# Four conv chunks of the next image made between two phases, with turned loops and one activation table

## The chip, the core and the metric

The kernel runs on one core of one Trainium2 chip. TensorE multiplies matrices, VectorE (DVE in the rows), ScalarE (ACT) and GpSimd (POOL) work on tiles in on-chip memory of 128 partitions (SBUF), SyncE (SP) only issues transfers, and 16 DMA engines carry them. ScalarE issues transfers too, in its own instruction order. TensorE writes to PSUM, eight banks of 512 f32 columns. Each engine runs its instructions in order and waits on semaphores that others raise; a transfer raises one when it has landed. The metric is the device time of one execution in microseconds, lower is better.

## What is computed

16 images of 64 channels and 224 x 224 points in f32 go through two layers:

```
x = x + conv3x3(gn(x), masked weights) + bias        # layer 0
y = gn(x)                                            # layer 1
y1 = depthwise 1x31, then 31x1, on channels 0..15 of y
x = x + gelu(w1 @ concat(y1, y[16:]) + b1)
```

gn is a group norm over 2 channels and all points. So each image needs its statistics before its conv, and the statistics of the conv's whole result before its second layer.

## The kernel before

**Tiling.** A partition holds one channel of one half of the image (2 x 64 = 128). The 112 rows of a half make CH = 28 chunks of BL = 4 rows; a chunk is a tile of 128 x 896 f32, 448 KB, which is loaded and stored as two halves of 224 KB, half 0 by SyncE and half 1 by ScalarE. The result of layer 0 of one image stays in SBUF as `x1`; the next image's conv overwrites it chunk by chunk.

**Per chunk c of the conv of image m.** `load_x` brings it into one of XS = 7 buffers `xt`. ScalarE's `norm` writes the normalized chunk as f16 (`zh`) and f32 (`z32`), GpSimd's `rest` writes the remainder `zl` = z32 - zh. TensorE's `conv_chunk` is three `conv_part`s (thirds), one for each kernel row, 36 matmuls each; the third q = 2 needs chunk c+1 normalized. VectorE's `conv_out` adds the two PSUM banks to `xt` into `x1` (three instructions), then `x1_stats` takes statistics. The conv uses banks 0 to 3 in two pairs, so chunk c needs chunk c-2 evacuated. SyncE's `save` writes the first 16 channels of x1 to DRAM (`s_x1_split`).

**Per chunk j of the mixing of image n.** SyncE's `load_d` brings the filtered channels from DRAM over the first 16 channels of x1 (2 x 56 KB), TensorE's `mix_chunk` multiplies into banks 4 and 5 (one pair for all images but the last, which has two), ScalarE's `gelu` reads it in three instructions, SyncE's `restore` (L240) brings the unfiltered channels back (2 x 56 KB), VectorE's `add` sums into the result buffer and raises `sum_done`, and `store` writes it out. There are four result buffers.

**Stages.** `images` orders them on every engine: `phase(n)` mixes image n and makes the conv of image m = n+1, chunk by chunk interleaved, and takes the input statistics of image n+2 (`chunk_stats`, `load_stats`, 448 KB per chunk). Conv chunk 0 of the image after is made at the end of the phase. `between(n)` finishes the statistics of x1, makes conv chunk 1 meanwhile, and filters the 16 channels (the planes stage): `load_plane` from DRAM, ScalarE's plane norm (L487), TensorE's `vertical(c)` (L687, L689 with planes), ScalarE's turn (L493), TensorE's `horizontal(c)` (with pa), VectorE's `plane_out(c)` (L932), ScalarE's `store_plane(c)` to DRAM. Between them VectorE takes input statistics, of chunks 0 to 11 in the plane loop and of 12 to 15 behind it. SyncE waits at the end (L361) until all planes are stored and then issues `load_d` for chunks 0 to 4.

**Loops.** On all engines a hardware loop over n holds `between(n)` and then `phase(n)`; its jump back falls between a phase and the next between. The first phase and the last images stand outside.

**Order around the change.** It is written by hand in the functions below. In a phase, ScalarE's round j is: norm of chunk j+3, `load_x` of j+6, `load_stats`, `store` of j-1, `gelu(j+1)`. SyncE's round j is: `restore(j+2)`, `store(j)`, `load_d(j+5)`, `load_x(j+6)`, `load_stats`, and every other round `save`. TensorE makes mixes 0, 1 and 2 first, and then in round j conv chunk j+2 and mix j+3.

## Time and profile before

| | us |
|---|---|
| median of 3 runs | 3985.02 |
| the runs | 3984.33, 3985.02, 4000.13 |
| the profiled execution | 4005.54, its span 4003.7 |

| engine | busy us | share of the span |
|---|---|---|
| TensorE matmul | 3392.0 | 85% |
| VectorE | 2864.5 | 72% |
| ScalarE | 2189.9 | 55% |
| GpSimd | 883.3 | 22% |
| DMA | 892.68 MB | mean 223 GB/s |

The profile is one execution. It gives busy time for each engine, groups of equal instructions with their mean time, the timeline with idle time ahead of an instruction and what ended it, and, for any stretch, busy time, TensorE's granted clock (1.0 is 2.4 GHz, 0.50 is 1.2 GHz) and the busy share of the DMA engines, which can read a little above 1. Matmuls overlap in the records, so a row that merges several has its own length, and starts are the better measure.

### The profile page before, as it was taken

What the parts mean: (1) busy time and instruction counts of PE and PEld (TensorE: products, weight loads), DVE (VectorE), ACT (ScalarE), POOL (GpSimd) and SP (SyncE); (2) the same over time, 40 slices, a digit from 0 to 9 for tenths busy, and PEclk for the clock granted to TensorE, in tenths of its full rate; (3) what the DMA queues carried; (4) which work ended last, traced back from release to release, by engine and by line L of the source; (5) the groups of instructions that cost most, each with busy time, mean ns of one, the idle gap of its engine ahead of it and who ended that gap; (6) DMA issues with size and microseconds to landing.
All of it is one profiled execution on the core that took longest, in us unless ns stands there. A gap on an engine that the chain in (4) does not pass through costs nothing.

```text
span 4003.7 us, 151857 instructions
## 1 busy us (share of the span) xinstructions
PE 3392.0 (85%) x60162; PEld 2480.8 (62%) x60162; DVE 2864.5 (72%) x4489; ACT 2189.9 (55%) x2845; POOL 883.3 (22%) x484
## 2 busy tenths in 40 slices
PE   1897969889798897969889798897979979799994
PEld 1675657657576565756657576565766656577670
DVE  5667858678586876858678586886858778585763
ACT  1335646466464655646556464655636556465655
POOL 0221313123131321303123031221303213131310
PEclk9998989999899998989989899898989999899995
DMA  9958788787888879888787888878888798886767
GB/s 218 226 130 239 222 223 247 204 252 215 224 242 228 240 215 243 226 216 245 212 243 217 222 241 222 241 212 231 239 220 239 212 250 223 223 248 192 206 173 199
DMA packets 422870, 892.68 MB, mean 223 GB/s; under 512 B 89412, under 2 KB 213444, under 8 KB 422084
## 3 DMA queue, kind: packets, MB, share of 16 engines
q1 hardware_dynamic: 256644, 532.41, 50.3%
q10 hardware_dynamic: 165440, 349.67, 30.8%
q8 instruction: 508, 8.32, 0.9%
q14 instruction: 278, 2.28, 0.2%
HBM read 569.77 MB, written 311.95 MB: 220 GB/s over the span
## 4 chain that ended last, share of the span: by engine, by line
PE 48%; DMA 20%; SPq 14%; issue 8%; DVE 5%; ACT 3%; ACTq 1%; POOL 0%; DVEq 0%; POOLq 0%
PE ps L586 36%; PE ps L614 7%; DMA planes<-s_x_split 5%; DMA s_dw_out<-work 5%; DMA x<-s_x_split 5%; SPq L240 3%; DMA gt<-in_x 3%; SPq L231 3%; PE ps L687 2%; PE ps L689 2%; SPq L225 2%; DMA x<-s_dw_out 2%; SPq L205 2%; SPq L216 2%; SPq L211 1%
## 5 line engine op out<-in xcount | busy, mean ns | idle before, releaser
L586 PE MATMUL ps<-zh,wt 64*64 64x448 f16 (+1 forms) x34560 | 1871.4, 344 | 46.5 <-DVE x L853 22.5
L586 PEld LDWEIGHTS ps<-zh,wt 64*64 64x64 f16 x34560 | 1220.2, 109 | 584.6 <-issue 265.6
L383 POOL TENSOR_TENSOR zl<-z,zh 128x896 f16<-128x896 f32 x448 | 866.2, 1933 | 2760.0 <-ACT z L417 2740.2
L586 PE MATMUL ps<-zl,wt 64*64 64x448 f16 (+1 forms) x17280 | 1087.9, 340 | 4.3 <-issue 4.3
L414 ACT ACTIVATE zh<-xt,v 128x896 f16<-128x896 f32 x448 | 509.3, 1137 | 464.9 <-PE ps L586 198.0
L586 PEld LDWEIGHTS ps<-zl,wt 64*64 64x64 f16 x17280 | 640.2, 108 | 193.1 <-issue 17.9
L614 PE MATMUL ps<-x,w1n 64*64 64x448 f32 x3584 | 491.6, 611 | 280.0 <-DMA x<-s_dw_out 161.9
L853 DVE SCALAR_TENSOR_TENSOR x<-ps,v,xt 64x448 f32<-64x448 f32 x896 | 612.2, 683 | 13.4
L842 DVE SCALAR_TENSOR_TENSOR gt<-gt,v,x 128x896 f32<-128x896 f32 x224 | 314.4, 1404 | 318.0 <-DMA x<-s_x_split 317.6
L861 DVE BATCH_NORM_STATS2 st<-x 128x6 f32<-128x448 f32 x896 | 516.5, 618 | 15.5
L417 ACT ACTIVATE z<-xt,v 128x896 f32<-128x896 f32 x448 | 501.6, 1120 | 0.0
L842 DVE SCALAR_TENSOR_TENSOR work<-work,v,x 128x896 f32<-128x896 f32 x224 | 343.5, 1533 | 128.1 <-DMA x<-s_x_split 115.0
L614 PEld LDWEIGHTS ps<-x,w1n 64*64 64x64 f32 x3584 | 151.3, 144 | 394.2 <-issue 303.2
L850 DVE SCALAR_TENSOR_TENSOR x<-ps,v,xt 128x448 f32<-128x448 f32 x448 | 302.0, 674 | 70.4 <-PE ps L586 41.1
L932 DVE TENSOR_TENSOR work<-ps,dbias 112x448 f32<-112x448 f32 x256 | 158.6, 620 | 232.3 <-PE ps L689 134.4
L724 DVE BATCH_NORM_STATS2 st<-xs 128x6 f32<-128x448 f32 (+1 forms) x448 | 254.0, 614 | 84.3 <-DMA xs<-in_x 83.6
L487 ACT ACTIVATE planes<-planes,bc 112x448 f32<-112x448 f32 x256 | 191.7, 759 | 220.3 <-DMA planes<-s_x_split 192.9
L687 PE MATMUL ps<-toe,planes 112*112 112x127 f32 x1024 | 222.0, 301 | 88.7 <-ACT pa L493 50.1
L447 ACT ACTIVATE work<-ps,v 64x448 f32<-64x448 f32 x448 | 281.7, 629 | 5.6
L447 ACT ACTIVATE gt<-ps,v 64x448 f32<-64x448 f32 x448 | 281.7, 629 | 5.6
L445 ACT ACTIVATE work<-ps,v 128x448 f32<-128x448 f32 x224 | 141.6, 632 | 254.8 <-PE ps L614 143.0
L445 ACT ACTIVATE gt<-ps,v 128x448 f32<-128x448 f32 x224 | 141.3, 631 | 228.3 <-PE ps L614 156.5
(96 smaller groups left out, 2093.4 us busy)
## 6 DMA issues: line engine op xcount, KB each, us to landing
xt<-in_x SPq DMA_DIRECT2D x454, 224.0 KB, 4.1
xt<-in_x ACTq DMA_DIRECT2D x442, 224.0 KB, 4.2
xs<-in_x SPq DMA_DIRECT2D x244, 224.0 KB, 5.1
planes<-s_x_split SPq DMA_DIRECT2D x256, 196.0 KB, 5.8
s_dw_out<-work ACTq DMA_DIRECT2D x256, 196.0 KB, 5.4
x<-s_dw_out SPq DMA_DIRECT2D x896, 56.0 KB, 3.2
x<-s_x_split SPq DMA_DIRECT2D x896, 56.0 KB, 3.4
out_y<-gt SPq DMA_DIRECT2D x224, 224.0 KB
```

The source lines that it names most:

```text
L383: nc.gpsimd.tensor_tensor(zl[:, ring(c), 1:W + 1], z32[:, c % 2], zh[:, ring(c), 1:W + 1], ALU.subtract).then_inc(zl_done, 1)
L414: nc.scalar.activation(zh[:, ring(c), 1:W + 1], xt[:, c % XS], ACT.Identity, bias=col(NB1), scale=col(R1)).then_inc(zh_done, 1)
L417: nc.scalar.activation(z32[:, c % 2], xt[:, c % XS], ACT.Identity, bias=col(NB1), scale=col(R1)).then_inc(z32_done, 1)
L445: nc.scalar.activation(flat(g[:, 0:2]), ps[:, b, 0:N], ACT.Gelu, bias=col(BU), scale=1.0)
L447: ins = nc.scalar.activation(flat(g[halves[h], 2:4]), ps[halves[1 - h], b + 1, 0:N], ACT.Gelu, bias=v[halves[h], BU:BU + 1], scale=1.0)
L586: ins = nc.tensor.matmul(ps[tile_of(h, g), conv_bank(c) + g, e * W:(e + nr) * W], wt[halves[h], hl, 3 * ky + kx, :], zz[halves[h], row:row ...
L614: ins = nc.tensor.matmul(ps[tile_of(h, g), mix_bank(n, j) + g, 0:N], w1n[halves[h], :], x1[halves[h], r:r + 2, :], start=True, stop=True)
L687: nc.tensor.matmul(o[:, m * H:m * H + BAND], planes[0][:, m * HH:(m + 1) * HH], band[:, PAD:TW], start=(m == 0), stop=False, skip_group_ch ...
L842: dve_.scalar_tensor_tensor(result(j), result(j), col(B0), x1[:, BL * j:BL * j + BL, :], ALU.add, ALU.add).then_inc(sum_done, 1)
L850: dve_.scalar_tensor_tensor(flat(x1[:, r:r + 2, :]), ps[:, b, 0:N], col(SOUT), flat(xt[:, j % XS, 0:2, :]), ALU.mult, ALU.add)
L853: ins = dve_.scalar_tensor_tensor(flat(x1[half, r + 2:r + 4, :]), ps[halves[1 - h], b + 1, 0:N], v[half, SOUT:SOUT + 1], flat(xt[half, j % ...
L861: ins = dve_.bn_stats(st2[:, 2 * j + r, :], x1[:, BL * j + 2 * r:BL * j + 2 * r + 2, :])
```

## The change

Five things are done.

1. ScalarE, TensorE and VectorE take `images_turned`: the loop holds `phase(n)` and then `between(n+1)`, so the jump back falls ahead of a phase. SyncE and GpSimd keep `images`.
2. A one-column Gelu activation (WARM) at the start of ScalarE's between, and Identity in place of Copy in the plane turn. The program then holds two table loads, both ahead of the loop, where before the loop held two per turn.
3. In `between`, conv chunks 2, 3, 4 and the first third of 5 of the next image are made, with their norms, rests and the load of x chunk 6. The thirds of 2 stand in planes 1, 4 and 7, those of 3 in planes 10, 12 and 14, the rest behind the planes. The other two thirds of 5 stand between mixes 0, 1 and 2.
4. x1 is still in use then, so VectorE evacuates chunks 0 to 3 (E = 4) in place into their `xt` buffers (`early_out`) and takes their statistics there. In the phase, GpSimd copies each to x1 once `sum_done` of that chunk allows it, and raises `moved`. `load_x` of chunks 7 to 10 and `save` of chunks 0 to 3 wait for `moved`.
5. SyncE issues `load_stats` of chunks 16 and 17 ahead of the wait for stored planes, and `load_d` of 3 chunks instead of 5 there, the other two behind restores 0 and 1.

```
@@ images
+        def images_turned(eng, phase, between):
+            phase(-1, False, True, True)
+            between(0, True, True)
+            with eng.Fori(0, NI - 3) as n:
+                phase(n, True, True, True)
+                between(n + 1, True, True)
...
@@ load_x
-            eng.wait_ge(evac_done, m * CH + c + 1)
+            if XS <= c < XS + E and not (isinstance(m, int) and m == 0):
+                eng.wait_ge(moved, E * (m - 1) + c - XS + 1)
+            else:
+                eng.wait_ge(evac_done, m * CH + c + 1)
@@ sync, save
+                if c < E and not (isinstance(m, int) and m == 0):
+                    sp.wait_ge(moved, E * (m - 1) + c + k)
@@ sync, phase
                     for j in range(2):
                         restore(n, j)
+                        load_d(j + 3)
...
                         if j + 6 < CH:
-                            load_x(sp, m, j + 6, (0,))
+                            if not mix or j:
+                                load_x(sp, m, j + 6, (0,))
@@ sync, between
+                if conv:
+                    load_x(sp, n + 1, XS - 1, (0,))
...
-                for u in range(4):
-                    sp.wait_ge(d_out[u], 1 + (n + 1) * 16 * QS)
-                for j in range(5):
-                    load_d(j)
                 if stats:
                     for k in range(SB, SB + 2):
                         load_stats(sp, n + 2, k, (0,))
+                for u in range(4):
+                    sp.wait_ge(d_out[u], 1 + (n + 1) * 16 * QS)
+                for j in range(3):
+                    load_d(j)
@@ gpsimd, phase
+                    if mix and conv and j < E:
+                        at = pool.snap(moves, min_val=2, max_val=NI * CH + 2)
+                        pool.wait_ge(evac_done, m * CH + j + 1 + EV0)
+                        pool.wait_ge(sum_done, at)
+                        pool.reg_add(moves, moves, 1 if j < E - 1 else CH - E + 1)
+                        nc.gpsimd.tensor_copy(x1[:, BL * j:BL * j + BL, :], xt[:, j]).then_inc(moved, 1)
-                    if conv and j + 3 < CH:
+                    if conv and j + 3 < CH and (not mix or j + 3 >= XS):
                         rest(m, j + 3)
@@ gpsimd, between
+                if conv:
+                    for c in range(3, XS):
+                        rest(n + 1, c)
@@ scalar, phase
-                            norm(m, j + 3)
+                            if not mix or j + 3 >= XS:
+                                norm(m, j + 3)
@@ scalar, between
+                nc.scalar.activation(col(WARM), col(PW), ACT.Gelu)
...
+                if conv:
+                    load_x(act, n + 1, XS - 1, (1,))
+                    norm(n + 1, 3)
+                    norm(n + 1, 4)
...
-                    nc.scalar.copy(flat(pa[:, c % 4]), ps[0:HH, 4 + c % 2, 0:N]).then_inc(pa_done, 1)
+                    nc.scalar.activation(flat(pa[:, c % 4]), ps[0:HH, 4 + c % 2, 0:N], ACT.Identity).then_inc(pa_done, 1)
...
+                    if conv and c in (5, 14):
+                        norm(n + 1, 5 if c == 5 else 6)
@@ tensor, phase
                     for j in range(3):
                         mix_chunk(n, j)
+                        if conv and j < 2:
+                            conv_part(m, 5, 1 + j, [])
                 for j in range(CH):
-                    if conv and j + 2 < CH:
+                    if conv and j + 2 < CH and not (mix and j < 4):
                         conv_chunk(m, j + 2)
@@ tensor, between, in the loop over planes c
+                    if conv and c in (1, 4, 7):
+                        conv_part(n + 1, 2, c // 3, [])
+                    if conv and c in (10, 12, 14):
+                        conv_part(n + 1, 3, (c - 10) // 2, [])
                     horizontal(c)
+                if conv:
+                    conv_chunk(n + 1, 4)
+                    conv_part(n + 1, 5, 0, [])
@@ vector, between
+                def early_out(c):
+                    conv_out(n + 1, c, xt[:, c])
+                    x1_stats(n + 1, c, xt[:, c])
+                if conv:
+                    early_out(0)
+                    early_out(1)
...
                     plane_out(c)
+                    if conv and c in (9, SPLIT - 1):
+                        early_out(2 + c // 10)
```

On SyncE, at the end of a between, before the change (L205 are the stats loads, L231 `load_d`, L240 `restore`):

```order
L205 DMA gt<-in_x 64x896
L361 ISA
L231 DMA x<-s_dw_out 16x896 [waits d_out2,d_out3,d_out1,d_out0]
L231 DMA x<-s_dw_out 16x896 x9
L200 REGISTER_ALU
L205 ISA [waits stat_used]
L205 DMA xs<-in_x 64x896
L200 REGISTER_ALU
L205 ISA [waits stat_used]
L205 DMA xs<-in_x 64x896
L235 ISA
L240 DMA x<-s_x_split 16x896 [waits mix_done]
```

and after it (L219, L252 and L261 are the same three):

```order
L214 REGISTER_ALU
L219 ISA [waits stat_used]
L219 DMA xs<-in_x 64x896
L214 REGISTER_ALU
L219 ISA [waits stat_used]
L219 DMA xs<-in_x 64x896
L389 ISA
L252 DMA x<-s_dw_out 16x896 [waits d_out2,d_out3,d_out1,d_out0]
L252 DMA x<-s_dw_out 16x896 x5
L256 ISA
L261 DMA x<-s_x_split 16x896 [waits mix_done]
L261 DMA x<-s_x_split 16x896
```

The two stats loads with their waits for `stat_used` moved from behind `load_d` to ahead of it.

On VectorE, behind the last plane (L932, `plane_out`), before:

```order
L932 TENSOR_TENSOR work<-ps,dbias 112x448 [waits d_out3,vb_done]
L719 ISA
L724 BN_STATS st<-xs 128x6 [waits s_in0]
L724 BN_STATS st<-xs 128x6
L724 BN_STATS st<-xs 128x6 [waits s_in1]
L724 BN_STATS st<-xs 128x6
```

and after (L987 is `plane_out`, L886, L889 and L897 are `early_out(3)`, L778 the stats of chunks 12 and 13, which raise `stat_used`):

```order
L987 TENSOR_TENSOR work<-ps,dbias 112x448 [waits d_out3,vb_done]
L886 SCALAR_TENSOR_TENSOR xt<-ps,v,xt 128x448 [waits conv_done]
L889 SCALAR_TENSOR_TENSOR xt<-ps,v,xt 64x448 x2
L897 BN_STATS st<-xt 128x6 [waits evac_done]
L897 BN_STATS st<-xt 128x6
L778 BN_STATS st<-xs 128x6 [waits s_in0]
L778 BN_STATS st<-xs 128x6
L778 BN_STATS st<-xs 128x6 [waits s_in1]
L778 BN_STATS st<-xs 128x6
```

Five instructions of the early evacuation now stand between the last plane and those statistics.

On ScalarE, from the first gelu of a phase on, before (L445 and L447 are `gelu`, L414 and L417 `norm`, L211 `load_x`):

```order
L443 ISA [waits stat_used]
L445 ACT_TABLE_LOAD
L445 ACTIVATE gt<-ps,v 128x448 [waits o_out0]
L447 ACTIVATE gt<-ps,v 64x448 x2
L410 ISA
L411 ISA [waits x_in3]
L414 ACTIVATE zh<-xt,v 128x4x224 [waits conv_top]
L417 ACTIVATE z<-xt,v 128x896 [waits zl_done]
L208 REGISTER_ALU
L211 ISA [waits evac_done]
L211 DMA xt<-in_x 64x896
```

and after, from gelu 1 to gelu 2 (L481 and L483 are `gelu`, L229 `load_x` of chunk 7, L219 `load_stats`, L234 `store`):

```order
L481 ACTIVATE gt<-ps,v 128x448 [waits o_out1,stat_used,mix_done]
L483 ACTIVATE gt<-ps,v 64x448 x2
L224 ISA
L229 ISA [waits moved]
L229 DMA xt<-in_x 64x896
L219 ISA [waits va_done,stat_used]
L219 DMA planes<-in_x 64x896
L234 ISA [waits sum_done]
L234 DMA out_y<-gt 64x896
L476 REGISTER_ALU
L481 ACTIVATE work<-ps,v 128x448 [waits o_out2,mix_done]
L483 ACTIVATE work<-ps,v 64x448 x2
```

The norms are gone from the first four rounds, and a wait for `moved` stands ahead of each of the gelus 2 to 5.

## Rows read from the trace of the kernel before

**Rows 1.** Stretches: length, busy of PE, PEld, DVE, ACT, POOL, clock, DMA share, GB/s.

```profile
1990.00:2021.00 31.00, 24.88 (x188) 23.74 (x186) 15.67 (x27) 13.10 (x22) 0.00 (x0) 0.89 1.05 278
2021.00:2030.20 9.20, 0.03 (x5) 0.05 (x4) 4.85 (x10) 0.00 (x0) 0.00 (x0) 0.72 0.66 180
2030.20:2041.20 11.00, 5.05 (x25) 1.19 (x29) 4.35 (x7) 8.93 (x11) 1.83 (x1) 0.50 0.52 125
2041.20:2066.80 25.60, 25.60 (x504) 17.99 (x500) 21.52 (x34) 17.37 (x23) 9.95 (x5) 0.92 0.87 239
2066.80:2103.00 36.20, 34.57 (x728) 24.92 (x724) 31.15 (x45) 23.12 (x30) 12.09 (x6) 1.00 0.99 278
```

**Rows 2.** TensorE's timeline, first mixes to conv chunk 6 (start, length, instruction).

```profile
2030.18 1.77 PE L614 MATMUL ps<-x,w1n 64*64 64x448 f32 x8 [9.18 <-DMA x<-s_dw_out]
2035.61 1.77 PE L614 MATMUL ps<-x,w1n 64*64 64x448 f32 x8 [3.65 <-ACT gt L447]
2039.67 1.77 PE L614 MATMUL ps<-x,w1n 64*64 64x448 f32 x8 [2.29 <-ACT gt L447]
2041.19 2.50 PE L586 MATMUL ps<-zh,wt 64*64 64x448 f16 x24
...
2049.16 1.33 PE L586 MATMUL ps<-zh,wt 64*64 64x448 f16 x24
...
2050.87 1.32 PE L586 MATMUL ps<-zh,wt 64*64 64x448 f16 x24
...
2066.81 1.33 PE L586 MATMUL ps<-zh,wt 64*64 64x448 f16 x24
```

**Rows 3.** Timelines of TensorE and ScalarE at the start of a between.

```profile
1966.14 0.38 PE L540 MATMUL ps<-mv,gavg 128*128 128x1 f32 x2 [3.55 <-issue]
...
1975.26 1.28 ACT L487 ACT_TABLE_LOAD   x1 [18.32 <-DVE bc L925]
1979.25 2.06 ACT L487 ACTIVATE planes<-planes,bc 112x448 f32<-112x448 f32 x3 [2.71 <-DMA planes<-s_x_split]
```

**Rows 4.** SyncE's timeline: last saves, first stats and plane loads, load_d, restores.

```profile
1962.00 3.47 SPq L225 DMA_DIRECT2D s_x_split<-x  x4
1970.68 1.20 SPq L205 DMA_DIRECT2D xs<-in_x  x2
...
1973.53 8.57 SPq L347 DMA_DIRECT2D planes<-s_x_split  x5
...
2025.89 5.05 SPq L231 DMA_DIRECT2D x<-s_dw_out  x10
...
2032.55 9.72 SPq L240 DMA_DIRECT2D x<-s_x_split  x6
```

**Rows 5.** ScalarE's timeline: table load at gelu 0, transfers ahead of gelu 2.

```profile
2032.16 1.28 ACT L445 ACT_TABLE_LOAD   x1 [14.21 <-PE ps L614]
2033.46 0.63 ACT L445 ACTIVATE gt<-ps,v 128x448 f32<-128x448 f32 x1
...
2040.18 0.48 ACTq L211 DMA_DIRECT2D xt<-in_x  x1
...
2042.27 0.63 ACT L445 ACTIVATE work<-ps,v 128x448 f32<-128x448 f32 x1 [0.73 <-DVE gt L842]
```

**Rows 6.** TensorE's timeline in the planes stage, the longest gap.

```profile
2007.66 0.56 PE L687 MATMUL ps<-toe,planes 112*112 112x127 f32 x2 [2.30 <-ACT pa L493]
```

**Rows 7.** VectorE's timeline: evacuation and statistics of a chunk, last plane_out, first add.

```profile
1957.43 0.69 DVE L850 SCALAR_TENSOR_TENSOR x<-ps,v,xt 128x448 f32<-128x448 f32 x1 [0.95 <-PE ps L595]
...
1959.55 1.15 DVE L861 BATCH_NORM_STATS2 st<-x 128x6 f32<-128x448 f32 x2
...
2022.92 0.62 DVE L932 TENSOR_TENSOR work<-ps,dbias 112x448 f32<-112x448 f32 x1 [1.92 <-DMA s_dw_out<-work]
...
2036.65 1.15 DVE L842 SCALAR_TENSOR_TENSOR gt<-gt,v,x 128x896 f32<-128x896 f32 x1 [8.89 <-DMA x<-s_x_split]
```

**Rows 8.** The page's groups: busy, mean ns, idle before.

```profile
L383 POOL TENSOR_TENSOR zl<-z,zh 128x896 f16<-128x896 f32 x448 | 866.2, 1933 | 2760.0 <-ACT z L417 2740.2
```

**Rows 9.** TensorE's timeline in the last image, which only mixes.

```profile
3957.85 1.77 PE L614 MATMUL ps<-x,w1n 64*64 64x448 f32 x8 [1.22 <-DMA x<-s_dw_out]
```

65 lines of the change are left out of this document (38 added, 27 removed).

## The prediction

> **What bounds the kernel now.** I read the busy time by stretches of one inner image first, because the shares over the whole span mix stages with different limits. Once conv chunks and mixes alternate, TensorE is busy 34.57 of 36.2 us at full granted clock (last line of [rows 1]); a mix and a conv together take 5.88 us (2049.16 to 2066.81 is three of them), 5.13 of it the conv's three thirds [rows 2]. Time that TensorE leaves unused lies around the planes stage: 9.2 us until filtered planes are back from DRAM, and 11 us in which three mixes run at half clock (second and third lines of [rows 1]). The change aims conv work at these holes.
>
> The second thing to see is the DMA column: 1.05 busy at 278 GB/s from 1990 to 2021, and 0.99 at 278 GB/s from 2066.8 to 2103 (first and last lines of [rows 1]). In the later planes stage, and in part of the conv stretch, DMA is as full as TensorE. Work that goes there on TensorE alone is free; work that brings its transfers closer together is not.
>
> **Part by part, for an inner image.** I follow three marks: T, the end of the last horizontal filter (2021.0), M, the first mix (2030.18), and the start of conv chunk 6 (2066.81) [rows 1, 2]. Conv chunks 0 and 1 were made early already. Now chunks 2 to 4 and a third of 5 go ahead of M, and the rest of 5 between mixes 0, 1 and 2. From chunk 6 on nothing is changed, so the shift of that mark is the whole effect.
>
> *Start of the planes stage.* The gain of the turned loops and of the single activation table should fall here: TensorE idles 3.55 us ("issue") at its jump back before the first group matmul, and a table load of 1.28 stands ahead of the plane norms. But the norms then wait 2.71 more for plane data, and start 5.7 us after SyncE issues the first plane load [rows 3, 4]. SyncE is idle from 1965.5 to 1970.7 [rows 4], where its own loop jumps back, and the change turns only the other loops. So I book no gain. The load of x chunk 6, now first on SyncE there, is one more issue: **+0.6 us** (0.48 for such an issue [rows 5], and the gap behind it).
>
> *Conv thirds among the planes.* A third takes 1.71 us (2049.16 to 2050.87) [rows 2], six of them 10.3. The first three, at planes 1, 4 and 7, fall where TensorE waits for data that DMA brings; the last such gap is 2.30 long, and the filters behind it run at part clock (0.56 for a pair at its start) [rows 6]. I price them at nothing: DMA at 1.05 is the cover. If DMA had room, they would cost up to their 5.1. The last three, at planes 10, 12 and 14, come behind 2007.66, where filters run nearly without a gap: 5.1 on the path, less 1.1 for clock and small gaps won back. Range 2.0 (DMA covers them too) to 6.0; I take **+4.0 us** for T.
>
> *From T to M.* Now plane_out of the last plane starts at 2022.92, after 1.92 for an older store, and ends at T+2.5; SyncE issues load_d at 2025.89, T+4.9; M follows 4.3 later [rows 2, 4, 7]. After, SyncE's two stats loads stand ahead of load_d, and the second waits for VectorE's stats of chunk 13. On VectorE these come behind early_out(3), which is what conv_out and x1_stats do now from 1957.43 to 1960.70, 3.3 us; stats of a chunk take 1.15 [rows 7]. So early_out(3) ends at T+5.8, stats of 13 at T+8.1, load_d goes at T+8.8. That is 3.9 late; for the stats transfers just ahead of it I make it **+4.0 us** (2.0 if the older store lands sooner, 5.0 if the transfers hold load_d up). Everything on SyncE queues behind that wait, the first restores included, and mix 0 with it. Conv 4 and the third of 5, 6.8 us, are hidden there, and TensorE idles again before M.
>
> *From M to conv 6.* Now 36.6 us: three mixes in 11.0, a first conv and mix of 7.97 instead of 5.88 because the clock is low, then three full steps [rows 2]. After: mixes 0 to 6, six steps, the last mix itself 1.8. Lower end of a step: mix 1 to mix 2 now, 4.06 us, at half clock and with gelu between them on one bank [rows 2]: 6 x 4.06 + 1.8 = 26.2. (The table load that goes away lies in the step before it, so this bound is without it.) Upper end: a step still brings 448 KB each of output, x and stats, and 112 KB each of restored and filtered planes; 1.6 MB at 278 GB/s are 5.8 us: 36.6. Between them a new wait decides: ScalarE's load of x chunk j+6 waits for GpSimd's copy of chunk j-1, and gelu j+1 is queued behind it. From a mix's end to its restore's issue 0.6 (31.95 to 32.55), to the add 4.1, add 1.15 [rows 2, 4, 7]; the copy 1.3, between the add's 1.15 on the same tile and GpSimd's 1.93 with two inputs [rows 8], nearer the first as it reads one; then ScalarE's three DMA issues before the gelu, 2.1 (2040.18 to 2042.27) [rows 5]. That is 9.25 us from mix j-1 to gelu j+1, 4.6 per chunk: 6 x 4.6 + 1.8 = 29.4. Gelu 5 moreover stands behind norm 7, whose x load leaves SyncE only behind restore 3 and store 1: 1.6 more, 31.0. With the first conv at part clock again, +2.1, it is 33.1: **-3.5 us** (-8.3 to +2.1).
>
> Sum: 0.6 + 4.0 + 4.0 - 3.5 = **+5.1 us an image**. Images 0 to 14 are followed by such a part, 15 x 5.1 = 77; the last loses two table loads, -3. Number 14, with no stats loads, has all six thirds exposed but no stats ahead of load_d; I leave it at the same price. The profiled execution took 4005.54 (span 4003.7), so it would take 4080; the runs' median is 3985.02, and with 74 added to it I predict **4060 us**. About 0.5%, 20 us, is what a measurement of this kernel can tell from no change.
>
> A rule to weigh: the row shows the table load ahead of gelu 0 at 1.28 us and the gelu 0.02 behind it; mix 0 to mix 1 takes 5.43, 1.37 more than the next step [rows 2, 5]. The Trainium skill, page "ScalarE: Activation LUTs", section "What ACT_TABLE_LOAD costs", adds a drain of about 1.38 us to the load, 2.66 in all. By that rule 1.4 more would go from each image, 21 us, and the sum would be some 4039; these rows leave no room for it.
>
> **Rivals.** *Faster: the early mixes run at the hand-over's pace.* If restores and copies keep up, M to conv 6 is 26.2 + 2.1 = 28.3, -8.3; with the lower ends for T and M, 0.6 + 2.0 + 2.0 - 8.3 = -3.7 an image: 3985 - 56 - 3 = 3926. At my own prices for the rest it becomes faster once M to conv 6 is under 28.0. For it: the last image, mixes alone, steps 2.99 (1.22 idle, 1.77 busy) [rows 9]. Against: that stream has two banks and neither x nor stats loads. *Slower still: DMA sets the early mixes.* Steps of 5.8 give +2.1; 0.6 + 4.0 + 5.0 + 2.1 = 11.7 an image: 4157. For: the share of 0.99 [rows 1]. Against: 0.87 in the stretch ahead of it. *No change, by the turned loops.* If SyncE's 5.2 us gap is a wait for an engine that the change frees, and not its jump back, planes start 5 us sooner: +0.1 an image, 3984. Against: everything that its next instructions wait for is long done. *No change, because stats don't hold up load_d* (the last store lands as late): +1.1 an image, 3999.
>
> **How the numbers follow.** The forecast with its near values, 4010 to 4115, gets 0.42; DMA-bound 0.14; the two no-change cases together 0.18; faster 0.26. So faster by over 0.5% 0.26, within 0.18, slower 0.56. Both signs hold much: the likeliest case alone spans 4010 to 4115, the range takes in most of the faster case and nearly all of the DMA-bound one, 3940 to 4155.
>
> **What would show it.** Right: first norm still 5.7 us behind the first plane load; load_d 8 to 9 us behind T, M 12 to 13; mixes 2 to 5 starting 4.5 to 5 apart, with gelus behind the wait for the copy; conv 6 some 33 behind M. Wrong: conv 6 under 28 behind M (faster); SyncE's gap gone (the turned loops pay); T not moved though three thirds stand late in the planes; load_d at T+5.

## The result, and the profile after

| | before | after |
|---|---|---|
| median | 3984.68 us (3984.04 to 4000.13, 4 runs) | 4064.76 us (4058.67 to 4073.03, 4 runs) |
| profiled execution | 4005.54 us (span 4003.7) | 4064.78 us (span 4063.0) |
| mean granted clock | 0.924 | 0.914 |

The ratio is 1.0182, with a 95% interval of 1.0158 to 1.0206: the changed kernel is 1.8% slower, 80 us by the medians. The forecast was 4060 us, 74 us more than before. The profiled executions lie 59 us apart, since that of before is 20 above its median; a comparison of the two traces therefore has 59 us to explain, 3.9 an image.

I follow the prediction's marks in image 7 of the kernel after: T is the end of the last horizontal filter, M the first mix, conv 6 the start of conv chunk 6. Four stretches (length, busy time of TensorE, its weight loads, VectorE, ScalarE and GpSimd, granted clock, DMA share, GB/s): the planes stage up to the norm of its last plane, from there to T, T to M, and M to conv 6.

```profile
2008.50:2041.50 33.00, 31.01 (x329) 26.25 (x330) 16.03 (x28) 18.82 (x30) 1.84 (x1) 0.94 0.98 240
2041.50:2053.30 11.80, 11.80 (x162) 10.49 (x162) 5.08 (x9) 4.42 (x6) 1.84 (x1) 1.00 0.86 244
2053.30:2066.70 13.40, 7.21 (x168) 5.03 (x168) 7.95 (x14) 0.00 (x0) 0.00 (x0) 0.89 0.49 132
2066.70:2096.60 29.90, 15.07 (x128) 5.20 (x128) 13.68 (x17) 16.49 (x24) 6.64 (x6) 0.61 0.82 232
```

Beside [rows 1]: the hole between T and M is longer, 13.4 us for 9.2, although TensorE now works in 7.2 of it. The stretch of mixes is shorter (29.9 for 36.6), and TensorE idles in half of it at a clock of 0.61. The conv work did go ahead; what it passed was lengthened by nearly as much.

TensorE from the last filters to conv 6, which answers to [rows 2]:

```profile
2053.12 0.38 PE L736 MATMUL ps<-toe,pa 112*112 112x127 f32 x2
2053.43 1.33 PE L631 MATMUL ps<-zh,wt 64*64 64x448 f16 x24
...
2059.73 0.75 PE L631 MATMUL ps<-zl,wt 64*64 64x448 f16 x12
2066.67 1.77 PE L659 MATMUL ps<-x,w1n 64*64 64x448 f32 x8 [6.19 <-DMA x<-s_dw_out]
...
2074.20 0.98 PE L659 MATMUL ps<-x,w1n 64*64 64x448 f32 x8 [0.50 <-ACT gt L483]
2077.66 1.77 PE L659 MATMUL ps<-x,w1n 64*64 64x448 f32 x8 [2.47 <-ACT work L483]
2082.10 1.77 PE L659 MATMUL ps<-x,w1n 64*64 64x448 f32 x8 [2.66 <-ACT work L483]
2086.17 1.77 PE L659 MATMUL ps<-x,w1n 64*64 64x448 f32 x8 [2.31 <-ACT gt L483]
2093.40 1.77 PE L659 MATMUL ps<-x,w1n 64*64 64x448 f32 x8 [5.45 <-ACT gt L483]
2096.66 2.46 PE L631 MATMUL ps<-zh,wt 64*64 64x448 f16 x24 [1.49 <-DVE x L889]
```

T is 2053.50, M 2066.67. Conv 4 and the third of conv 5 end at 2060.48, and 6.19 us of idleness follow. Mixes 2 to 5 start 3.5 to 4.4 us apart, sooner than the forecast's 4.5 to 5, and wait for gelu; mix 6 comes 7.2 behind mix 5.

SyncE, which answers to [rows 4]:

```profile
1989.78 2.25 SPq L246 DMA_DIRECT2D s_x_split<-x  x4
1998.55 0.54 SPq L229 DMA_DIRECT2D xt<-in_x  x1
...
2002.19 8.63 SPq L372 DMA_DIRECT2D planes<-s_x_split  x5
...
2058.56 1.52 SPq L219 DMA_DIRECT2D xs<-in_x  x2
2060.35 3.79 SPq L252 DMA_DIRECT2D x<-s_dw_out  x6
...
2079.48 1.03 SPq L261 DMA_DIRECT2D x<-s_x_split  x2
2080.70 0.52 SPq L234 DMA_DIRECT2D out_y<-gt  x1
2081.27 1.32 SPq L252 DMA_DIRECT2D x<-s_dw_out  x2
2082.85 0.47 SPq L229 DMA_DIRECT2D xt<-in_x  x1
```

The idle time behind the saves is still there, 1992.03 to 1998.55. load_d goes out at T+6.9 behind the two stats loads; in [rows 4] it was T+4.9. The last row is the lower half of x chunk 7, which goes out behind restore 3, store 1 and a load of filtered planes.

VectorE between the last planes and the first add, which answers to [rows 7]:

```profile
2053.54 0.62 DVE L987 TENSOR_TENSOR work<-ps,dbias 112x448 f32<-112x448 f32 x1 [0.24 <-PE ps L736]
2054.08 0.68 DVE L886 SCALAR_TENSOR_TENSOR xt<-ps,v,xt 128x448 f32<-128x448 f32 x1
...
2056.19 1.15 DVE L897 BATCH_NORM_STATS2 st<-xt 128x6 f32<-128x448 f32 x2
...
2070.96 1.15 DVE L914 SCALAR_TENSOR_TENSOR gt<-gt,v,x 128x896 f32<-128x896 f32 x1 [9.41 <-DMA x<-s_x_split]
```

early_out(3), 3.3 us from 2054.08, stands ahead of the statistics of chunks 12 and 13 (both done by T+6), for which SyncE's stats loads wait. The last plane_out came at T+0.04 and not behind an older store as in [rows 7], so all of this is 2 us sooner than forecast.

From the timelines of TensorE, VectorE and SyncE I took the same marks in each of images 1 to 13 of every kernel; the table has their medians in us (medians need not add up). "Gap" is SyncE's idle time behind the last save, "start" the last stats of x1 to the first plane load; "to T" counts from the first vertical filter, and is the length of the planes stage.

| kernel | gap | start | to 1st vertical | to T | T to load_d | T to M | M to conv 6 | conv 6 to last stats | period |
|---|---|---|---|---|---|---|---|---|---|
| before | 5.11 | 11.33 | 6.60 | 40.86 | 4.27 | 8.35 | 35.67 | 138.53 | 242.15 |
| after | 5.98 | 13.15 | 6.28 | 44.69 | 6.88 | 13.00 | 30.33 | 138.56 | 246.05 |
| e1 | 5.98 | 12.98 | 6.35 | 45.10 | 3.33 | 10.70 | 30.69 | 138.74 | 243.93 |
| e2 | 0.24 | 8.82 | 7.70 | 45.33 | 7.00 | 13.01 | 29.44 | 138.40 | 243.14 |
| e3 | 5.23 | 11.54 | 5.64 | 41.30 | 4.49 | 8.49 | 38.25 | 137.51 | 242.41 |
| e4 | 0.29 | 8.07 | 5.87 | 41.98 | 4.35 | 8.34 | 39.21 | 137.73 | 241.62 |
| e5 | 5.85 | 13.26 | 6.38 | 44.42 | 7.63 | 13.97 | 30.11 | 137.85 | 245.22 |
| e6 | 5.92 | 13.24 | 6.36 | 44.91 | 3.24 | 6.09 | 33.29 | 138.06 | 242.03 |
| e7 | 0.24 | 9.00 | 7.05 | 45.02 | 4.26 | 8.10 | 30.78 | 137.96 | 238.05 |
| e8 | 4.50 | 10.65 | 6.63 | 40.60 | 4.56 | 8.61 | 36.73 | 137.45 | 241.13 |
| e9 | 5.93 | 13.32 | 6.61 | 41.49 | 7.40 | 13.84 | 29.44 | 137.73 | 242.80 |
| e10 | 0.24 | 9.23 | 7.30 | 44.57 | 3.68 | 7.81 | 30.13 | 137.99 | 237.70 |
| e11 | 0.24 | 9.09 | 7.36 | 44.48 | 3.67 | 7.77 | 29.49 | 138.47 | 237.06 |
| e12 | 0.24 | 8.89 | 7.21 | 41.81 | 4.35 | 8.56 | 29.64 | 138.48 | 234.92 |

After against before: start +1.8, planes stage +3.8, T to M +4.65, M to conv 6 -5.3, nothing behind conv 6. With the -0.3 up to the first vertical filter these medians add to 4.7, while the median period grows by 3.90; the means of the same images are +1.9, -0.15, +3.7, +4.5 and -5.75, 4.2 in all, and the spans' 59.3 us are 3.95 for each of 15 images. Everything else here asks why each of these terms is there.

### The profile page after: what moved, and what is told of

Read it like the earlier page. It is cut to its first block, busy times and chain, and to the rows that moved or that the text cites. A ratio compares the mean times of both kernels' runs of the same rounds, so it can differ in the third digit from the quotient of the medians.

```text
span 4063.0 us, 151703 instructions
## 1 busy us (share of the span) xinstructions
PE 3402.3 (84%) x60162; PEld 2439.4 (60%) x60162; DVE 2891.8 (71%) x4489; ACT 2162.3 (53%) x2834; POOL 926.8 (23%) x544
## 3 DMA queue, kind: packets, MB, share of 16 engines
q10 hardware_dynamic: 165440, 349.67, 30.3%
q8 instruction: 518, 8.49, 0.9%
## 4 chain that ended last, share of the span: by engine, by line
PE 51%; DMA 17%; SPq 12%; issue 8%; DVE 8%; ACT 2%; ACTq 2%; POOL 0%; DVEq 0%; POOLq 0%
PE ps L631 36%; PE ps L659 6%; DMA x<-s_x_split 5%; PE ps L734 4%; DMA planes<-s_x_split 4%; PE ps L736 4%; DMA gt<-in_x 2%; DMA x<-s_dw_out 2%; SPq L261 2%; SPq L252 2%; DMA s_dw_out<-work 2%; SPq L246 2%; DVE st L778 2%; SPq L234 2%; SPq L229 2%
## 5 line engine op out<-in xcount | busy, mean ns | idle before, releaser
L631 PEld LDWEIGHTS ps<-zh,wt 64*64 64x64 f16 x34560 | 1198.4, 109 | 584.2 <-issue 258.8
L408 POOL TENSOR_TENSOR zl<-z,zh 128x896 f16<-128x896 f32 x448 | 854.0, 1906 | 2336.9 <-ACT z L453 2328.7
L659 PE MATMUL ps<-x,w1n 64*64 64x448 f32 x3584 | 504.0, 631 | 349.1 <-DMA x<-s_dw_out 119.8
L889 DVE SCALAR_TENSOR_TENSOR x<-ps,v,xt 64x448 f32<-64x448 f32 x776 | 529.7, 683 | 11.6
L897 DVE BATCH_NORM_STATS2 st<-x 128x6 f32<-128x448 f32 x776 | 447.3, 618 | 13.4
L481 ACT ACTIVATE gt<-ps,v 128x448 f32<-128x448 f32 x224 | 141.7, 632 | 523.7 <-PE ps L659 481.5
L987 DVE TENSOR_TENSOR work<-ps,dbias 112x448 f32<-112x448 f32 x256 | 157.3, 619 | 257.8 <-PE ps L736 243.4
L481 ACT ACTIVATE work<-ps,v 128x448 f32<-128x448 f32 x224 | 141.8, 633 | 317.5 <-PE ps L659 177.3
L778 DVE BATCH_NORM_STATS2 st<-xs 128x6 f32<-128x448 f32 (+1 forms) x448 | 254.0, 613 | 75.6 <-DMA xs<-in_x 74.9
L886 DVE SCALAR_TENSOR_TENSOR x<-ps,v,xt 128x448 f32<-128x448 f32 x388 | 261.4, 674 | 61.5 <-PE ps L631 39.2
L483 ACT ACTIVATE work<-ps,v 64x448 f32<-64x448 f32 x448 | 282.0, 630 | 5.7
L483 ACT ACTIVATE gt<-ps,v 64x448 f32<-64x448 f32 x448 | 282.0, 629 | 5.7
```

The lines of the kernel that those rows point to most:

```text
L408: nc.gpsimd.tensor_tensor(zl[:, ring(c), 1:W + 1], z32[:, c % 2], zh[:, ring(c), 1:W + 1], ALU.subtract).then_inc(zl_done, 1)
L481: nc.scalar.activation(flat(g[:, 0:2]), ps[:, b, 0:N], ACT.Gelu, bias=col(BU), scale=1.0)
L483: ins = nc.scalar.activation(flat(g[halves[h], 2:4]), ps[halves[1 - h], b + 1, 0:N], ACT.Gelu, bias=v[halves[h], BU:BU + 1], scale=1.0)
L631: ins = nc.tensor.matmul(ps[tile_of(h, g), conv_bank(c) + g, e * W:(e + nr) * W], wt[halves[h], hl, 3 * ky + kx, :], zz[halves[h], row:row ...
L659: ins = nc.tensor.matmul(ps[tile_of(h, g), mix_bank(n, j) + g, 0:N], w1n[halves[h], :], x1[halves[h], r:r + 2, :], start=True, stop=True)
L778: ins = dve_.bn_stats(st1[:, bass.ds(2 * k + r, 1), :].rearrange("p a s -> p (a s)"), chunk[:, 2 * r:2 * r + 2, :])
```

## The experiments

Medians of a few runs of before move between 3985 and 4004 us from one set to the next, so I give each kernel's ratio to the runs of before of its own set. The changed kernel's is 1.0182, from a set of its own with four runs of before; it was not run again beside the kernels below. So a gain over it that is read from two ratios is uncertain by some 20 us, and I lean on the stretches of the traces more than on it.

### What holds up load_d: e1

```
-                if stats:
-                    for k in range(SB, SB + 2):
-                        load_stats(sp, n + 2, k, (0,))
                 for u in range(4):
                     sp.wait_ge(d_out[u], 1 + (n + 1) * 16 * QS)
                 for j in range(3):
                     load_d(j)
+                if stats:
+                    for k in range(SB, SB + 2):
+                        load_stats(sp, n + 2, k, (0,))
```

> The changed kernel with one step undone: SyncE waits for the stored planes and issues load_d of 3 chunks ahead of the stats loads of chunks 16 and 17, as before the change. Theory (the wait for stats of chunk 13 is what holds load_d back): its issue goes from 7.0 us behind T to 4 to 5, M follows from 13.0 behind T at 9 to 10, and 14 images x 3 us make the kernel some 45 us faster than the changed one, 4020. Rival (the last plane's store lands as late anyway): load_d still 6.5 to 7 behind T, 4065.

Measured: 4044.97 us, ratio 1.008 (1.0054 to 1.0106). load_d went from T+6.88 to T+3.33, as the theory has it, but M only from 13.0 to 10.7, where 9 to 10 was expected; the ratios give some 41 us and the period 32 of the 45 expected. The rows of image 7 (SyncE, then TensorE) show what is late next:

```profile
2045.54 3.58 SPq L252 DMA_DIRECT2D x<-s_dw_out  x6
...
2048.35 0.75 PE L631 MATMUL ps<-zl,wt 64*64 64x448 f16 x12
2052.70 1.77 PE L659 MATMUL ps<-x,w1n 64*64 64x448 f32 x8 [3.59 <-issue]
```

Mix 0 waits 3.59 us for "issue", nothing that the profile shows, right behind the early conv work. That is the length of TensorE's idle time at its jump back in [rows 3] (3.55). The turned loop has put the jump here, and conv 4 and the third of 5 stand ahead of it: 6.8 + 3.6 = 10.4.

### SyncE's gap: e2

```
-            images(sp, phase, between)
+            images_turned(sp, phase, between)
...
-            images(pool, phase, between)
+            images_turned(pool, phase, between)
...
                             if j + 6 == CH:
+                                sp.wait_ge(evac_done, (m + 1) * CH + 1)
                                 load_edge(m + 1, 1)
-                            load_x(sp, m + 1, j + 6 - CH, (0,))
+                                sp.dma_start(xt[halves[0], 0], x[m + 1][:, 0:BL, :]).then_inc(x_in[0], 16)
+                            else:
+                                load_x(sp, m + 1, j + 6 - CH, (0,))
```

(The last edit takes the wait of x chunk 0 ahead of the edge's load; what it waits for is the same.)

> The changed kernel with SyncE's and GpSimd's loops turned too, so that their jump back falls ahead of the phase. Theory (the gap of 5 to 6.7 us between SyncE's last save and its next load is its own jump back, and it sets when the planes start): the gap falls under 1 us, the first plane load comes 5 to 6 us earlier behind the last statistics (13.2 us now), and of it about 1.5 us come back as a later first restore: 13 x 4.3 us, 4010. Rival (that gap is a wait for another engine or for DMA): unchanged gap, 4065. Second rival (the planes stage is bound by bytes): planes start earlier but last as much longer, 4050.

Measured: 4031.83 us, ratio 1.0056 (1.0029 to 1.0083): 50 us less than the changed kernel by the ratios, 44 by the period and 29 by the spans. SyncE's timeline in image 7:

```profile
1979.95 2.43 SPq L246 DMA_DIRECT2D s_x_split<-x  x4
1982.63 0.48 SPq L229 DMA_DIRECT2D xt<-in_x  x1
...
1987.23 2.52 SPq L375 DMA_DIRECT2D planes<-s_x_split  x4
```

The gap is 0.24 us in place of 5.98, so it was SyncE's own jump back, and the plane loads go 4.3 us sooner. Of that, 1.4 is lost again before the first filter and 0.6 in the planes stage. The jump now stands ahead of restore 0, behind load_d. Here M is 6 us behind load_d and it is hidden; in e4 it isn't.

### What lengthens the planes stage: e5 and e9

e5 moves all six thirds to planes 0 to 8:

```
-                    if conv and c in (1, 4, 7):
-                        conv_part(n + 1, 2, c // 3, [])
-                    if conv and c in (10, 12, 14):
-                        conv_part(n + 1, 3, (c - 10) // 2, [])
+                    if conv and c in (0, 1, 2):
+                        conv_part(n + 1, 2, c, [])
+                    if conv and c in (4, 6, 8):
+                        conv_part(n + 1, 3, (c - 4) // 2, [])
```

> The changed kernel with one edit: the thirds of conv 2 stand at planes 0, 1 and 2 and those of conv 3 at planes 4, 6 and 8, where TensorE waits for plane data, none behind plane 8. Theory (the forecast's term for T: thirds at planes 10, 12 and 14 stand where filters run without a gap and cost 4 us): the stretch from the first vertical filter to T falls from 44.7 us to 41 to 42, the rest stays, 45 us less than the changed kernel in all. Rival (the planes stage is longer because DMA brings its data later, with x loads and stats loads among them): the stretch stays at 44 to 45 and the time within 10 us of the changed kernel's.

Measured: 4065.69 us, ratio 1.0171 (1.0138 to 1.0204), no change from the changed kernel. The theory as I had put it falls: no third stands late, and first vertical to T is 44.4 us for 44.7. But the time moved within the stage. ScalarE's norm of the last plane, in image 7 of the changed kernel:

```profile
2041.49 0.76 ACT L530 ACTIVATE planes<-planes,bc 112x448 f32<-112x448 f32 x1 [0.36 <-DMA planes<-s_x_split]
```

and in e5:

```profile
2039.50 0.76 ACT L530 ACTIVATE planes<-planes,bc 112x448 f32<-112x448 f32 x1 [0.78 <-DMA planes<-s_x_split]
```

The first verticals stand at 2008.46 and 2003.11, the T's at 2053.50 and 2047.57. Medians of images 4 to 8:

| | 1st vertical to last norm | last norm to T |
|---|---|---|
| before | 32.5 | 8.3 |
| after | 33.0 | 11.7 |
| e5 | 36.4 | 8.1 |
| e9 | 32.4 | 8.7 |

So in the changed kernel the late thirds do stand on the path (the 3.4 us behind the last norm are two thirds of 1.71 each), while in e5 the same work delays the last norm by 3.4. The rival, DMA's bytes, doesn't say this: the last norm is late in e5 with the same transfers. What does say it is TensorE's own time. The planes stage of image 7 in before, and the stretch from the first vertical filter to the last norm in e5:

```profile
1980.10:2021.00 40.90, 34.48 (x256) 33.14 (x256) 17.97 (x31) 18.76 (x31) 0.00 (x0) 0.87 0.98 253
2003.11:2039.50 36.39, 36.39 (x433) 30.83 (x434) 16.31 (x30) 18.83 (x30) 1.83 (x1) 0.92 0.88 223
```

Before, TensorE idles 6.4 us of the stage; in e5 it never idles up to the last norm, while DMA's share is down to 0.88. In the median six thirds raise its busy time in the stage from 34.3 to 43.2 us and take the idle time from 6.6 to 1.5. How TensorE's queue delays the last norm is read from the code: the planes go in a ring of four buffers, SyncE loads plane c+4 only when the vertical filter of plane c is done, and ScalarE norms it then; conv work on TensorE ahead of that filter delays the load. The idle time covers about three thirds; the next three are paid, wherever they stand.

e9 tests that by number (it doesn't tell the ring from TensorE's time alone). Conv 2 goes ahead of the stage, where TensorE idles 9.7 us, and three thirds remain in it:

```
+                if conv:
+                    conv_chunk(n + 1, 2)
                 vertical(0)
...
                     if conv and c in (1, 4, 7):
-                        conv_part(n + 1, 2, c // 3, [])
-                    if conv and c in (10, 12, 14):
-                        conv_part(n + 1, 3, (c - 10) // 2, [])
+                        conv_part(n + 1, 3, c // 3, [])
```

> The changed kernel with one edit: conv 2 whole stands ahead of the first vertical filter, where TensorE idles 9.7 us, and the thirds of conv 3 take the places at planes 1, 4 and 7; nothing stands behind plane 7. e5 showed that thirds at planes 0 to 8 cost what late ones do: the norm of the last plane came at 36.4 us behind the first vertical in place of 33.0, and T 8.1 behind it in place of 11.7. Theory: the planes go in a ring of four buffers (a vertical filter frees one, SyncE loads the next plane, ScalarE norms it, TensorE filters it), so conv work on TensorE anywhere in it lengthens the stage, past what its idle time covers. Three thirds fewer in it: first vertical to T falls from 44.7 to 41 to 42 us, the first vertical itself stays, M follows T as before at 13.0: 45 us less than the changed kernel, about 4020. Rival: DMA sets the stage by its bytes (x chunk 6 is the added one): 44 to 45 and a time within 10 us of 4065.

Measured: 4036.74 us, ratio 1.0125 (1.0104 to 1.0146). First vertical to T is 41.5 (before: 40.9), and conv 2 is hidden whole ahead of the stage:

```profile
1982.11 0.77 PE L631 MATMUL ps<-zl,wt 64*64 64x448 f16 x12
1987.31 0.76 PE L734 MATMUL ps<-toe,planes 112*112 112x127 f32 x2 [4.43 <-ACT planes L530]
```

TensorE still waits 4.43 us there. Of the 45 us expected some 23 by the ratios are to be seen, 33 by the profiled spans and 49 by the period (3.25 us an image). The size of the gain is uncertain within that; the planes stage is shorter in each of images 1 to 13, by 3.2 us in the median.

### Where the turned loops put their jumps: e6

e1, with conv 4 and conv 5 among the mixes, so that nothing stands between the last filter and TensorE's jump:

```
-                        if conv and j < 2:
-                            conv_part(m, 5, 1 + j, [])
+                        if conv:
+                            conv_part(m, 4, j, [])
...
                         mix_chunk(n, j + 3)
+                    if mix and conv and j < 3:
+                        conv_part(m, 5, j, [])
...
-                if conv:
-                    conv_chunk(n + 1, 4)
-                    conv_part(n + 1, 5, 0, [])
```

> The kernel of e1_load_d_first with one more edit on TensorE: conv 4 and the first third of conv 5 no longer stand behind the last plane; the thirds of conv 4 go behind mixes 0, 1 and 2 and those of conv 5 behind mixes 3, 4 and 5. In e1 load_d goes 3.3 us behind T, but mix 0 starts 7.4 us behind load_d, at 10.7, with 3.6 us in which TensorE waits for nothing. Theory: that is TensorE's own jump back, which the turned loop puts here, behind 6.8 us of conv work: 6.8 + 3.6 = 10.4. Without the conv work ahead of it the jump is hidden behind the filtered planes' way and mix 0 starts 7.4 to 7.8 us behind T; from mix 0 to conv 6 nothing changes (30 to 31.5), since the mixes wait for gelu and restores. 3 us an image, 45 us less than e1, about 10 us below before. Rival: the filtered planes land no sooner than 10.7 (DMA), then mix 0 stays at 10.7 and the time is e1's or up to 30 us above it by later conv thirds.

Measured: 4014.13 us, ratio 1.0037 (1.0021 to 1.0053): some 17 us less than e1 by the ratios and 28 by the period, for the 45 expected, and above before, not below it. M comes 6.1 us behind T, even sooner than the 7.4 expected, so TensorE's jump was what held it at 10.7. But M to conv 6 grew from 30.7 to 33.3, against expectation, and 2.3 of that lie between mix 0 and mix 1. TensorE's and ScalarE's rows:

```profile
2031.34 1.77 PE L659 MATMUL ps<-x,w1n 64*64 64x448 f32 x8 [6.00 <-DMA x<-s_dw_out]
...
2030.38 1.53 ACTq L219 DMA_DIRECT2D xs<-in_x  x2
2035.97 0.63 ACT L481 ACTIVATE gt<-ps,v 128x448 f32<-128x448 f32 x1 [14.70 <-issue]
```

Mix 0 ends at 2033.11; gelu 0 starts only at 2035.97, and ends its wait by "issue". ScalarE had issued its last stats loads until 2031.91 and then jumped back, 4.1 us. They wait for the statistics of chunk 13 as SyncE's did. Each engine of a turned loop has its jump at this place, and each is late for another reason.

### The turned loops and the one table alone: e3, e8, e4

e3 is the kernel before with TensorE's, ScalarE's and VectorE's loops turned and one activation table; e8 has the table's edit alone; e4 is e3 with SyncE and GpSimd turned too, with e2's edit at the load of x chunk 0 and without one wait of SyncE's stats loads that another one implies. The table's part:

```
+                nc.scalar.activation(col(WARM), col(PW), ACT.Gelu)
...
-                    nc.scalar.copy(flat(pa[:, c % 4]), ps[0:HH, 4 + c % 2, 0:N]).then_inc(pa_done, 1)
+                    nc.scalar.activation(flat(pa[:, c % 4]), ps[0:HH, 4 + c % 2, 0:N], ACT.Identity).then_inc(pa_done, 1)
```

> The kernel before with the turned loops on ScalarE, TensorE and VectorE and the single activation table alone, no early chunks. Theory (SyncE sets the start of the planes, so only the table load ahead of the first gelu pays): first plane load and first vertical as before, mix 0 to mix 1 shorter by 1.3 us, 15 x 1.3 = 20 us faster than before, 3965. Rival (the turned loops shorten the chain to the planes): 5 us more per image, 3900.

Measured for e3: 4024.94 us, ratio 1.0049 (1.0031 to 1.0066), slower and not faster.

> The kernel before with one edit: copies of the planes by the identity of the gelu table and one gelu at the start of between, so that no table is loaded in the loop; no loop is turned. Theory one (a table load of 1.28 us goes from mix 0 to mix 1): 19 us less than before. Theory two, from e3, which came out 20 us slower in place of 20 faster: add(0), which waits for the first restore, stands ahead of conv 0's evacuation, for which conv 2 waits; SyncE issues that restore behind its own queue at the same time as ever, so mixes 1 and 2 come sooner and conv 2 doesn't: within 8 us of before, mix 0 to mix 1 near 4.1 us, mix 2 to conv 2 longer by as much.

Measured for e8: 3995.31 us, ratio 0.999 (0.9969 to 1.001). One thing isn't as the expectation has it: its trace holds 15 table loads, where before has 29 and e3 has 2. One is left in each turn, at the one-column gelu, ahead of a wait of 13.7 us for plane data (image 7). So e8 takes the load away from mix 0 to mix 1, which is what its theories are about, but not out of the loop. Mix 0 to mix 1 fell by 1.0 us in e8 (5.43 to 4.45) and by 1.3 in e3 (4.17), and mix 2 to mix 6 rose by 2.0 and 3.6 (25.51 to 27.46 and 29.06). Image 7 of e3, TensorE, VectorE and SyncE:

```profile
2044.88 1.77 PE L628 MATMUL ps<-x,w1n 64*64 64x448 f32 x8 [2.21 <-ACT gt L460]
2049.22 2.45 PE L600 MATMUL ps<-zh,wt 64*64 64x448 f16 x24 [2.57 <-DVE x L867]
...
2045.60 1.15 DVE L856 SCALAR_TENSOR_TENSOR gt<-gt,v,x 128x896 f32<-128x896 f32 x1 [13.14 <-DMA x<-s_x_split]
...
2047.60 1.38 DVE L867 SCALAR_TENSOR_TENSOR x<-ps,v,xt 64x448 f32<-64x448 f32 x2
...
2033.49 5.05 SPq L244 DMA_DIRECT2D x<-s_dw_out  x10
...
2040.16 1.16 SPq L253 DMA_DIRECT2D x<-s_x_split  x2
```

Mix 2 is sooner, 8.15 us behind mix 0 for 9.49 in [rows 2], but conv 2 stands 12.5 behind mix 0 for 11.0. Conv 2 waits for the evacuation of a conv chunk, which VectorE does behind add 0, and add 0 waits for restore 0, which SyncE issues behind ten loads of filtered planes and two of stats. A sooner mix 1 is worth nothing here. The table load's gain ended in a wait for the restore: theory two of e8. In e8 itself conv 2 starts 1.5 us behind the end of mix 2 in the median, where before it starts at once. e3 also loses 1.3 us of period beyond e8, some 20 us in all; its wait for the restored x is longer (3.4 us from mix 0 to the restore's issue, 2.4 in [rows 2, 4]), but why it is so in the median too (2.93 for 2.20) is open.

> The kernel before with all five loops turned and the single table, no early chunks (in the loads of stats SyncE leaves out a wait for va_done that its wait for the stored planes implies). Theory: the first plane load comes 5 us earlier than in the kernel with three turned loops, but SyncE's jump back now stands right ahead of the first restore, which it delays by about 4 us; what is left is 1 to 2 us an image, 3945. Rival (the restore isn't on the path): all 5 us are gained, 3895.

Measured for e4: 4006.16 us, ratio 0.9993 (0.9968 to 1.0018): no change from before, where 3945 us had been expected. SyncE starts the planes 3.3 us sooner, and then:

```profile
2037.74 1.19 SPq L218 DMA_DIRECT2D xs<-in_x  x2
2043.10 4.69 SPq L253 DMA_DIRECT2D x<-s_x_split  x6
```

its jump, 4.2 us long here (2038.93 to 2043.10), stands ahead of restore 0, which goes 7.4 us behind M in the median for 2.2. Turning SyncE's loop moves the gap to another place where it is waited for; in the changed kernel M was late enough to hide it.

### All of it together: e7, e10, e11, e12

e7 joins e6, early thirds as in e5, early_out(2) and (3) at planes 6 and 12, GpSimd's loop turned, and SyncE's loop cut in the middle of the planes stage, where four planes are loaded ahead (e2's edit at the load of x chunk 0 is in it too):

```
+            with sp.Fori(0, NI - 3) as n:
+                second_half(n, True, True)
+                phase(n, True, True, True)
+                first_half(n + 1, True, True)
```

(first_half is SyncE's `between` up to the load of plane 11, second_half the rest.)

> All of it in one kernel: e6, the early thirds of e5 with early_out(2) and (3) at planes 6 and 12, GpSimd's loop turned, and SyncE's loop turned so that its jump back falls in the middle of the planes stage, behind plane load 11, where four planes are loaded ahead. Theory (the terms add): before + 26 (e1's surplus is 30 to 40, less 45 for e6 gives -10) - 35 for the thirds - 50 for SyncE's gap ahead of the first plane load: 80 to 110 us below before, ratio 0.973 to 0.98. Rival: the planes stage is bound by DMA (266 GB/s, share 1.00 in 33 us of it), so that a sooner start and less conv work in it end at the same rate: the gain is half of that, 40 to 50 us. Second rival: SyncE's jump back in the planes costs what it gave at their start.

Measured: 3966.36 us, ratio 0.9922 (0.9891 to 0.9953), faster than before, but 31 us and not 80 to 110. The period is 4.1 us shorter than before's: the start gives 2.3, M to conv 6 4.9, and the planes stage takes 4.2 back (e5's finding, of the same set of runs; TensorE is busy there without a gap up to the last norm, as in e5).

e10 puts conv 2 ahead of the first vertical and the thirds of conv 3 at planes 1, 4 and 7, as e9:

> The kernel of e7_all_moved with conv 2 ahead of the first vertical filter and the thirds of conv 3 at planes 1, 4 and 7. Theory of e9: first vertical to T from 45.0 to 41.5 to 42; the first vertical filter comes 16 us behind the last stats, so that conv 2 fits ahead of it with 0 to 1 us to spare: 2.5 to 3.5 us an image, 3966 - 45 = 3920 (3915 to 3930). Rival (DMA sets the stage): 3960 to 3970. If conv 2 isn't covered there, since the planes come 4 us sooner here than in e9, it gives back up to 2 us an image: 3950.

Measured: 3957.58 us, ratio 0.9916 (0.9899 to 0.9932). The planes stage stayed at 44.6 us: the expectation missed. In images 4 to 8 the last norm came at 33.6, 1.2 us later than in e9, but T 10.9 behind it for 8.7.

e11 adds one edit on SyncE, its half of x chunk 7 ahead of restore 3:

```
                 for j in range(CH):
+                    if mix and conv and j == 1:
+                        load_x(sp, m, j + 6, (0,))
                     if mix and j + 2 < CH:
                         restore(n, j + 2)
...
-                            if not mix or j:
+                            if not mix or j > 1:
```

> The kernel of e10 with one more edit: SyncE issues its half of the load of x chunk 7 ahead of restore 3, not behind restore 3, store 1 and a load of filtered planes. Theory (mix 6 stands 7.2 us behind mix 5 where the others stand 3.2 to 4.4 apart, since gelu 5 waits for norm 7, whose data come last by that queue): mix 6 comes 2 to 3 us sooner, 30 to 45 us less than e10. Rival (restores set the pace: the load now stands ahead of restore 3 and holds up add 3 and its successors): mix 2 to mix 6 unchanged or longer, the time within 8 us of e10's.

Measured: 3944.98 us, ratio 0.9883 (0.9866 to 0.9899). Mix 2 to mix 6 went from 20.15 to 18.69, 1.5 us of the 2 to 3 expected, and M to conv 6 fell by 0.6; the ratio's fall of 0.0033 is 13 us, and the two intervals just touch. The time is short of the expectation's 30 to 45 us. Its rows explain e10's miss too. TensorE, then VectorE, at the end of the planes stage:

```profile
1994.29 0.73 PE L757 MATMUL ps<-toe,pa 112*112 112x127 f32 x2 [2.61 <-DVE work L1006]
...
1990.36 0.68 DVE L905 SCALAR_TENSOR_TENSOR xt<-ps,v,xt 128x448 f32<-128x448 f32 x1
...
1993.54 1.14 DVE L1006 TENSOR_TENSOR work<-ps,dbias 112x448 f32<-112x448 f32 x2
```

early_out(3), which I had put behind plane 12, holds plane_out 13, and the filters wait 2.61 us for it. e12 moves it:

```
-                    if conv and c in (6, 12):
-                        early_out(c // 6 + 1)
+                    if conv and c in (4, 9):
+                        early_out(2 + c // 9)
```

> The kernel of e11 with one edit on VectorE: early_out(2) stands behind plane 4 and early_out(3) behind plane 9, not behind planes 6 and 12. In e11 TensorE waits 2.61 us for plane_out 13, which stands behind early_out(3) (3.3 us with its stats), and the last plane's norm to T takes 10.9 us where e9 took 8.7. Theory: behind plane 9 VectorE waits for plane data, so the work is covered: first vertical to T from 44.5 to 42, 2 to 2.5 us an image, 30 to 38 us less than e11: 3907 to 3915, ratio 0.979 to 0.981. Rival (the stage is then held by its ring of planes, lengthened by SyncE's jump back in it and by work at plane 9): 44 and a time within 10 us of e11's.

Measured: 3930.7 us, ratio 0.9831 (0.9801 to 0.9861), 68 us less than before. The planes stage is 41.8 us, with the last norm to T at 8.3; the theory holds. Of the 30 to 38 us expected from e11, 21 show in the ratios (0.0052) and 38 in the spans (3955.3 and 3917.1). The same stretches as above, first vertical to T, T to M, and M to conv 6:

```profile
1930.45:1972.30 41.85, 36.95 (x386) 33.36 (x382) 26.70 (x47) 22.61 (x35) 3.67 (x2) 0.96 0.96 252
1972.30:1981.00 8.70, 0.00 (x0) 0.00 (x1) 4.84 (x9) 0.00 (x0) 0.00 (x0) 0.68 0.61 172
1981.00:2010.50 29.50, 19.98 (x290) 11.46 (x290) 11.99 (x17) 16.61 (x24) 5.76 (x6) 0.85 0.87 239
```

The hole between T and M is as long as in [rows 1] and empty again; the conv work stands ahead of the first filter and between the mixes, where the time was free.

## Why the prediction was right, point by point

**The sum.** +5.1 us an image was forecast, 74 us in all; measured are +3.9 by the profiled executions and 80 us by the medians. The time is right, and so is the reading that delays ahead of M outweigh what is saved behind it. Of the signs named for being right, M at 12 to 13 held (13.0) and the first norm stands 5.4 us behind the first plane load for 5.7; load_d at 8 to 9, the mixes' 4.5 to 5 apart and conv 6 at 33 did not (6.9, 3.2 to 4.5, 30.3).

**Start of the planes, +0.6: too small, +1.8 measured.** That the turned loops give nothing here held: SyncE's gap stayed and set the start, and e2 shows that it is its jump back. The added issue cost 0.8 (next issue to first plane load 3.64 us for 2.85, from the rows of SyncE after and [rows 4]). The other 0.9 is a longer gap, 5.98 for 5.11, which no row announced.

**Planes stage, +4.0: the size right (+3.8), the reason half right.** The late thirds were on the path where I had put them (3.4 us behind the last norm). The step that failed is the other half, "I price them at nothing: DMA at 1.05 is the cover". DMA's share isn't the cover. e5 put all thirds under it and they cost as much; the first three were nearly free because TensorE idles 6.6 us in the stage before, and six thirds use that up (1.5 left). With three (e9) the stage is 3.2 us shorter. Had the change put its thirds early, I would have forecast 4 us too little.

**T to M, +4.0: near, 4.65 measured, but of other parts.** I forecast load_d 3.9 later; it was 2.6 later (6.88 for 4.27). The reason given, stats loads ahead of it that wait for VectorE behind early_out(3), is confirmed by e1, where load_d came at 3.33. The start of early_out(3) was mis-placed: it is T+0.6, not T+2.5, since the last plane_out doesn't wait for an older store any more. The rest, some 2 us, is load_d's own way: load_d to M takes 6.0 to 6.5 us in the four kernels with the stats loads just ahead (after, e2, e5, e9), 4.3 in before and 2.9 to 4.3 in e6, e7, e10, e11 and e12, which have load_d first (medians of the difference itself). e1 parts this from TensorE's work, since it moves the stats loads alone: the loads for mix 0 land 2.5 us behind load_d's issue there (median), 5.8 in the changed kernel. I had booked 0.1 for that. And I called conv 4 and the third "hidden there"; under the later load_d they were, but in e1 they and the jump behind them set M.

**M to conv 6, -3.5: too little, -5.3 measured (35.7 to 30.3), and the pace had another reason.** The forecast's step of 4.6 us was the hand-over: restore, add, copy, then ScalarE's loads ahead of the gelu. Without the clock's 2.1 that gave 31.0, which is near 30.3 by errors that cancel. The rows show what paced mixes 1 to 5, a gelu of the kernel after:

```profile
2084.02 0.64 ACT L481 ACTIVATE gt<-ps,v 128x448 f32<-128x448 f32 x1 [2.16 <-PE ps L659]
```

Gelu 4 starts 0.15 us behind the end of its own mix, and mix 5 starts 0.23 behind the end of that gelu. In the medians gelus 0, 1, 2 and 4 start 0.06 to 0.24 us behind their mixes; only gelu 3 is held up by ScalarE's issues, by 0.7. So the one pair of banks sets the pace: mix, gelu (1.9), next mix. I had that as a lower end, 4.06 a step, with the mix at half clock. Mixes 1 and 2 come right behind thirds of conv 5 and take 0.97, and their steps are 3.2. The first five steps took 19.7 us for the 23 forecast. Gelu 5, behind norm 7, did cost more than the 1.6 us that I gave it: mix 6 comes 7.1 behind mix 5 for 6.2, and e11, which sends x 7 sooner, took 1.5 off mix 2 to mix 6. Conv 6 then waits 1.5 us for the evacuation of conv 4, which I hadn't booked. The 2.1 for a first conv at part clock fell away: conv 6 does start at half clock (2.46 us for 1.33), but that lies behind the mark. Conv 6 to the last stats took 138.56 us for 138.53: mix 7 comes 2.3 us later behind conv 6 than before, mix 13 only 0.6. Why it catches up wasn't tested.

**The table load.** The forecast gave its removal nothing beyond the step of mixes. e8, with the load gone from that step, shows no measurable change. The row [rows 5] has 1.28 us; e3 and e8 show 1.3 and 1.0 us less from mix 0 to mix 1. The Trainium skill, "ScalarE: Activation LUTs", "What ACT_TABLE_LOAD costs", would have had 2.66 go; no kernel here shows the drain.

**The rivals.** "Faster" needed M to conv 6 under 28.0, and it was 30.3 with T and M at their forecast prices. "DMA sets the early mixes" fell: 0.82 of DMA's time in that stretch, and steps of 4.4 at most up to mix 5. "No change, by the turned loops" fell with SyncE's gap, "stats don't hold up load_d" with e1. My errors in the terms (1.2 too little at the start, 0.65 too little from T to M, 1.8 too much behind M) cancelled in part, and those within the last two terms did so again. A forecast that is right to 5 us of 80 by such terms has had luck. So has the guess for image 14, which I left at the same price: by its own marks its planes stage is 12.0 us longer (40.2 for 28.3) and M to conv 6 is 10.8 shorter.

## What to carry to other kernels

Work moved ahead of a hand-over must be priced against the idle time, in that stage, of the engine that does it, and not by the share of the busiest other resource: here TensorE had 6.6 us to spare in a stage that looked bound by DMA, and got 10.3 us of extra work. Turning a loop doesn't remove its jump, it moves it; each engine's jump wants a place where that engine is ahead (SyncE's in the middle of the planes, TensorE's right behind its last filter), and queued waits, such as loads of statistics, belong behind the loads that the next stage starts with. The idea of the change pays once its parts are placed: with its conv work ahead of the first filter and among the mixes, load_d first, the jumps placed, and the evacuations where VectorE waits anyway, the kernel takes 0.983 of before.

## What the runs showed of the hardware

**A jump back costs 3.6 to 6 us.** SyncE's gap is 4.5 to 6 us (4.50 in e8, 5.11 before, 5.98 after, 0.24 where the jump stands elsewhere) and 4.2 at its other place in e4, ScalarE's 4.1 (e6), TensorE's 3.6 (e1 and [rows 3]). The rows mark it as "issue" or as plain idleness of a queue. It is far above the 0.1 to 0.3 us between two issues. The Trainium skill, "Runtime: NRT & Kernel Launch", "Instruction fetch mechanics", says that a taken branch to a target outside the fetched window has to wait for its instructions by DMA; the gaps agree in kind, and no run here separates the fetch from the rest.

**A GpSimd instruction can hold up VectorE.** VectorE's add of two tensors takes 1.15 us, but 2.72 where GpSimd's subtraction started 0.06 us ahead of it; VectorE's row and GpSimd's of the kernel after:

```profile
2090.66 2.72 DVE L914 SCALAR_TENSOR_TENSOR gt<-gt,v,x 128x896 f32<-128x896 f32 x1 [4.38 <-DMA x<-s_x_split]
...
2085.42 0.93 POOL L426 COPY x<-xt 128x896 f32<-128x896 f32 x1 [3.84 <-DVE work L914]
2090.60 1.83 POOL L408 TENSOR_TENSOR zl<-z,zh 128x896 f16<-128x896 f32 x1 [4.25 <-ACT z L453]
```

GpSimd ends at 2092.43, and the add 0.95 later, so nearly all of the add's 1.15 us lies behind it. The Trainium skill, "SBUF — State Buffer", "SBUF: two separate sides", has the two share a port pair that one of them holds for a whole instruction; these rows agree. The copy with one input takes 0.93 us, half of the subtraction's 1.83.

**Mixes alone run at the lower clock.** From M to conv 6 of the changed kernel TensorE is busy half of the time and the granted clock is 0.61 on average. Mixes 0 and 3 to 6 take 1.77 us and conv 6 begins with 2.46, the 1.2 GHz level (0.94 and 1.33 at 2.4 GHz); mixes 1 and 2, right behind conv thirds, take 0.94 and 0.98. In e12, with conv thirds between all the mixes, the clock is 0.85.
